# Layers 1 and 2 of a four-layer kernel reordered: sums finished on GpSimd and TensorE, fp32 turns, fewer filler matmuls

## The edit

The sums forward + backward + bonus of the denominators of layers 1 and 2 and of layer 1's numerator are made on GpSimd; layer 2's numerator on TensorE in one go; layer 3's denominator and numerator apart, the numerator behind layer 2's output matmuls. Both denominators of layers 1 and 2 go through one ln and exp. Gamma comes into the gate by a matmul with diag(gamma). GpSimd rounds the large weights in halves, and a part of the absolute sum is on VectorE. The rounded activations stay fp32 with the rounding constant in them, are turned as fp32, and the copy from PSUM takes the constant off. The root for the layer norm is on ScalarE. The fillers of layers 1 and 2 are cut, those of layer 2's second half from 30 matmuls to 10. Two of the four casts of layer 3's gate weights stand behind y8. In the part of the diff left out, x is loaded over ScalarE's queue, the down weights come in three transfers, and a few small operations at the start change places.

```diff
-
-ABS_PIECES = ((0, 0, CH * C), (1, 0, HID), (1, HID, 2 * HID), (2, 0, HID), (2, HID, 2 * HID))
+H_PIECES = ((0, HALF_C), (HALF_C, HC))
+
...
                     bonus_in, 1)
-            def ternary(i):
+            def add_back(l, k, n, signal):
+                pool.wait_ge(bonus_in, n)
+                pool.wait_ge((backed1, backed2)[l - 1], 1 + k)
+                nc.gpsimd.tensor_tensor(mix[:, l, :, k], mix[:, l, :, k], back[:, :, k, 0:TOK], ALU.add).then_inc(
+                    signal, 1)
+
+            def ternary(i, part=slice(None)):
                 pool.wait_ge(w_scale, i + 1)
-                nc.gpsimd.tensor_scalar(raw[i][:], raw[i][:], w_inv[:, i:i + 1], ROUND, ALU.mult,
+                nc.gpsimd.tensor_scalar(raw[i][:, part], raw[i][:, part], w_inv[:, i:i + 1], ROUND, ALU.mult,
                                         ALU.add).then_inc(w_round, 1)
             def inverse_root(i):
             nc.gpsimd.tensor_copy(idb[:], idf).then_inc(turns_done, 1)
...
             row_kv(1, k_rest[:])
             bonus_kv(0)
+            cap_bonus(1)
+            bonus_kv(1)
             pool.wait_ge(comb_split, 1)
-            bonus_kv(1)
+            cap_bonus(2)
             add_bonus(1, 0, 3 * CH)
             bonus_kv(2)
+            add_back(1, 0, 1, den_sum)
             add_bonus(2, 0, 4 * CH)
+            cap_bonus(3)
             bonus_kv(3)
+            add_back(2, 0, 2, den_sum)
             add_bonus(1, 1, 5 * CH)
+            add_back(1, 1, 3, num1_sum)
             ternary(0)
             pool.wait_ge(sumsq, 1)
...
             nc.gpsimd.tensor_tensor(s_(0, RR), s_(0, SS), half[:, 0:1], ALU.pow).then_inc(rms, 1)
             inverse_root(0)
-            ternary(1)
+            ternary(1, slice(0, HID))
+            ternary(1, slice(HID, 2 * HID))
             pool.wait_ge(sumsq, 2)
             inverse_root(1)
-
-            pool.wait_ge(h_gelu, 1)
-            ternary(2)
-
-            pool.wait_ge(h_var, 1)
-            link(nc.gpsimd.tensor_scalar(ln[:, 0:1], bn2[:, 1:2], L2_EPS, 1.0, ALU.add, ALU.mult))
-            nc.gpsimd.tensor_tensor(ln[:, 1:2], ln[:, 0:1], half[:, 1:2], ALU.pow).then_inc(h_std, 1)
+            pool.wait_ge(x_ready, 2)
+            pool.wait_ge(ld_vec, 16)
+            nc.gpsimd.tensor_tensor(x_b2[:], x[:], b2[:], ALU.add).then_inc(xb_ready, 1)
+            ternary(2, slice(0, HID))
+            ternary(2, slice(HID, 2 * HID))
+
             pool.wait_ge(h_sq, 2)
             link(nc.gpsimd.tensor_tensor(s_(2, SS), s_(2, SS), s_(2, SS2), ALU.add))
             inverse_root(2)
-
-            pool.wait_ge(x_ready, 2)
-            pool.wait_ge(h_quant, len(H_PIECES))
-            pool.wait_ge(ld_vec, 16)
-            nc.gpsimd.tensor_tensor(x_b2[:], x[:], b2, ALU.add).then_inc(xb_ready, 1)
...
+            weights_abs(0)
             tables_of(LN_EXP)
-            recip(1)
-            recip(2)
+            act_e.wait_ge(den_sum, 2)
+            recip(mix[:, 1:3, :, 0], mix[:, 1:3, :, 0])
+            weights_abs(1)
             tables_of(GELU)
-            weights_abs(0)
-            tanh_of_x(1)
-            copy_x()
+
+            act_e.wait_ge(down_done, 1)
+            nc.scalar.activation(t_tok[:], down_ps, ACT.Tanh, scale=0.5).then_inc(tanh_ready, 1)
+            nc.scalar.activation(x[:], down_ps, ACT.Copy).then_inc(x_ready, 1)
             square_y(1)
-            ternary_out(0, 0)
-            weights_abs(1)
-            copy_y(1)
+            ternary_out(0, 1)
             weights_abs(2)
-            tanh_of_x(2)
+            act_e.wait_ge(y_turned, 1)
+            nc.scalar.activation(y_t[:].rearrange("p c t -> p (c t)"), turn_y_ps, ACT.Identity,
+                                 bias=half[:, 2:3]).then_inc(y_copied, 1)
+            act_e.wait_ge(x_ready, 2)
+            nc.scalar.activation(t_tok[:], x[:], ACT.Tanh, scale=0.5).then_inc(tanh_ready, 1)
+            ternary_out(1, 2, slice(0, HID))
             square_y(2)
-            ternary_out(1, 0)
-            copy_y(2)
-            ternary_out(1, 1)
+            ternary_out(1, 3, slice(HID, 2 * HID))
             weights_abs(3)
-            weights_abs(4)
             for n in range(2):
...
                 nc.scalar.activation(hid[:, n * HALF:(n + 1) * HALF], z_t[:, n * HALF:(n + 1) * HALF], ACT.Gelu,
                                      scale=0.5).then_inc(h_gelu, 1)
             tables_of(LN_EXP)
-            recip(3)
-            tables_of(GELU_TANH)
+            act_e.wait_ge(h_var, 1)
+            link(nc.scalar.activation(ln[:, 0:1], bn2[:, 1:2], ACT.Ln, bias=half[:, 4:5]))
+            nc.scalar.activation(ln[:, 1:2], ln[:, 0:1], ACT.Exp, scale=-0.5).then_inc(h_std, 1)
+            ternary_out(2, 4, slice(0, HID))
             for n in range(2):
                 act_e.wait_ge(h_norm, n + 1)
                 w = HALF + n
                 nc.scalar.activation(hid_sq[:, n * HALF:n * HALF + w], hid[:, n * HALF:n * HALF + w], ACT.Square,
                                      scale=HID ** -0.5, accum_out=s_(2, (SS, SS2)[n])).then_inc(h_sq, 1)
-            ternary_out(2, 0)
...
-            def unrounded(dst, src, signal):
-                nc.vector.tensor_scalar(dst, src, ROUND, QMAX, ALU.subtract, ALU.min).then_inc(signal, 1)
+            def rounded(i, dst, src, signal):
+                nc.vector.tensor_scalar(dst, src, s_(i, SCALE), ROUND, ALU.mult, ALU.add).then_inc(signal, 1)
             def apply_gate(l):
...
-            backs = sent(scan_back(1, 0))
+            scan_back(1, 0)
             weigh(0)
-            after(backs)
-            add_back(1, 0, 1).then_inc(den_sum, 1)
             scan_forward(2, 0)
             weigh(1)
+            dve.wait_ge(den_sum, 1)
+            scan_back(2, 0)
             weigh(2)
-            dve.wait_ge(den_sum, 1)
-            backs = sent(scan_back(2, 0))
             scan_forward(1, 1)
-            after(backs)
-            add_back(2, 0, 2).then_inc(den_sum, 1)
-            backs = sent(scan_back(1, 1))
-            dve.wait_ge(bonus_in, 3)
-            after(backs)
-            link(add_back(1, 1, 3))
+            scan_back(1, 1)
+            scan_forward(2, 1)
+            dve.wait_ge(out_scale, 2)
             gate(1)
-            scan_forward(2, 1)
-
-            dve.wait_ge(gate_turned, 1)
-            dve.wait_ge(ld_vec, 16)
-            nc.vector.tensor_tensor(gate_gamma[:], gate_ps[1], gamma, ALU.mult).then_inc(gg_ready, 1)
+            scan_back(2, 1)
             weight_scale(0)
-
+            dve.wait_ge(ld_w[1], 16)
+            nc.vector.tensor_reduce(wsum[:, 4:5], raw[1][:, HID:2 * HID], AX.X, ALU.add,
+                                    apply_absolute_value=True).then_inc(w_abs_dve, 1)
+
+            def half_of(a, n):
+                return a[:, n * HALF:(n + 1) * HALF]
             apply_gate(1)
-            dve.wait_ge(gg_ready, 1)
-            link(nc.vector.scalar_tensor_tensor(y_gam[:], t_tok[:], 1.0, gate_gamma[:], ALU.add, ALU.mult))
+            nc.vector.scalar_tensor_tensor(y_gam[:], t_tok[:], 1.0, gate_gamma_ps, ALU.add, ALU.mult).then_inc(
+                gam_ready, 1)
+            dve.wait_ge(gam_ready, 1)
             link(peak(0, y_gam[:]))
...
-            link(rounded(0, y_gam[:]))
-            unrounded(y_q[:], y_gam[:], y_quant)
+            rounded(0, y_r[:], y_gam[:], y_quant)
             dequant(0)
-            for c in range(CH):
-                back_of(2, c, 1).then_inc(back2_done, 1)
+            gate(2)
+            scan_forward(3, 0, (0,))
             dve.wait_ge(out_done, 1)
             dve.wait_ge(dq_ready, 1)
             dve.wait_ge(x_ready, 1)
             nc.vector.scalar_tensor_tensor(x[:], out_ps[1], s_(0, DQ), x[:], ALU.mult, ALU.add).then_inc(x_ready, 1)
-            dve.wait_ge(num2_sum, 1)
-            gate(2)
+            scan_forward(3, 0, (1,))
             apply_gate(2)
             dve.wait_ge(y_ready, 2)
-            weight_scale(1)
             link(peak(1, y_tok[2][:, 0:C]))
             link(nc.vector.tensor_scalar(s_(1, STEP), s_(1, PEAK), L2_PEAK_MIN, 1.0 / QMAX, ALU.max, ALU.mult))
             scale_of(1)
-            dve.wait_ge(sumsq, 2)
             dve.wait_ge(y_turned, 1)
-            link(rounded(1, y_tok[2][:, 0:C]))
-            unrounded(y_q[:], y_tok[2][:, 0:C], y_quant)
+            rounded(1, y_r[:], y_tok[2][:, 0:C], y_quant)
+            scan_forward(3, 1, (0,))
+            dve.wait_ge(y_turned, 2)
+            dve.wait_ge(out_done, 1)
+            nc.vector.tensor_scalar(y_t[:].rearrange("p c t -> p (c t)"), turn_y_ps, ROUND, QMAX, ALU.subtract,
+                                    ALU.min).then_inc(y_copied, 1)
             dequant(1)
-            dve.wait_ge(den_sum, 2)
-            scan_back(3, 0)
-            scan_forward(3, 0)
-
-            def half_of(a, n):
-                return a[:, n * HALF:(n + 1) * HALF]
+            scan_forward(3, 1, (1,))
             for n in range(2):
                 dve.wait_ge(z_done, n + 1)
                 dve.wait_ge(ld_b1, 16)
```

(157 more changed lines are left out.)

121 lines of the change are left out of this document (60 added, 61 removed).

## What the kernel has to compute

```python
# gate of every layer, with its own w and u
num = nf + nb - ekv + euk * vf          # forward scan, backward scan, bonus
den = df + db - ek + euk
base = sigmoid(r) * (num / maximum(den, 1e-08))
out = base * (0.8 + 0.2 * tf)
# layers 1 and 2: quantised linear layers
def act_quant(x):
    scale = 127.0 / clip(max(abs(x), axis=-1), 1e-05)
    return clip(round(x * scale), -128.0, 127.0) / scale
def weight_quant(w):
    scale = 1.0 / clip(mean(abs(w)), 1e-05)
    return clip(round(w * scale), -1.0, 1.0) / scale
def bitlinear158(x, w, b):
    return einsum('bsd,od->bso', act_quant(rms_norm(x)), weight_quant(w)) + b
# layer 2: bitlinear158 (256 -> 1024), silu, gelu, layer_norm, bitlinear158 (1024 -> 256)
```

## Baseline

| | before |
|---|---|
| time, median of 3 runs | 69.55 us (69.46 to 69.75) |
| the profiled execution, its own time | 69.74 us |
| its span, slowest core (8 cores: 65.9 to 68.0) | 68.0 us |
| busy PE / DVE / ACT / POOL | 54.8 / 51.0 / 36.8 / 20.3 us |
| filler matmuls in the trace | 132 passes, 19.5 us |
| mean granted TensorE clock, this core | 0.900 |

### Profiler output for the unedited kernel

How to read it: one execution, slowest core, us unless ns; L and a number is a source line. 1 busy time by engine, 2 the same in 40 slices (tenths; PEclk the granted TensorE clock), 3 DMA queues, 4 the chain that set the end, 5 groups by cost and what they waited for, 6 DMA issues and landing times.

```text
span 68.0 us, 1112 instructions; the slowest of 8 cores (65.9 to 68.0 us)
## 1 busy us (share of the span) xinstructions
PE 54.8 (81%) x380; PEld 47.4 (70%) x380; DVE 51.0 (75%) x137; ACT 36.8 (54%) x72; POOL 20.3 (30%) x37
## 2 busy tenths in 40 slices
PE   3999999999999978669910870599999996899640
PEld 3998899898858847548700250599999995688520
DVE  0069976838999998895899399996961928998920
ACT  3445891963392896863349996800299905315000
POOL 5208400079667404500680000397001460000000
PEclk9999999999999999999995555555599999999999
DMA  0868999999999999999999810000000000000002
GB/s 0 202 88 212 275 305 279 274 349 327 368 344 238 395 379 381 299 246 294 323 318 313 285 58 10 0 0 0 0 0 0 0 0 0 0 0 10 0 0 77
DMA packets 2841, 11.30 MB, mean 166 GB/s; under 512 B 460, under 2 KB 1020, under 8 KB 2068
## 3 DMA queue, kind: packets, MB, share of 16 engines
q1 hardware_dynamic: 2692, 11.19, 53.6%
q10 hardware_dynamic: 144, 0.05, 0.3%
HBM read 11.10 MB, written 0.13 MB: 165 GB/s over the span
## 4 chain that ended last, share of the span: by engine, by line
PE 58%; DVE 23%; ACT 8%; issue 5%; POOL 3%; DVEq 0%; ACTq 0%
PE ps L894 20%; PE ps L921 10%; PE ps L1062 8%; DVE back L571 4%; POOL raw L327 3%; PE ps L1113 3%; PE ps L1051 3%; DVE mix L567 2%; DVE act L861 2%; ACT L493 2%; DVE wg L627 2%; DVE z_t L790 2%; ACT w21q L411 2%; PE ps L906 1%; DVE h L712 1%
## 5 line engine op out<-in xcount | busy, mean ns | idle before, releaser
L894 PE MATMUL ps<-ones 128*128 128x128 f32 x132 | 19.5, 305 | 1.2 <-DVE ones L636 1.0
L894 PEld LDWEIGHTS ps<-ones 128*128 128x128 f32 x132 | 18.2, 218 | 1.7 <-DVE ones L636 1.0
L571 DVE TENSOR_TENSOR_SCAN back<-row,ps 128x255 f32<-128x255 f32 x16 | 10.0, 662 | 0.0
L327 POOL TENSOR_SCALAR raw<-raw,w_inv 128x2048 f32<-128x2048 f32 (+1 forms) x3 | 4.6, 1545 | 16.3 <-DVE w_inv L598 16.3
L921 PE MATMUL ps<-y,up_w 128*128 128x128 f32 (+1 forms) x52 | 7.1, 285 | 0.0
L921 PEld LDWEIGHTS ps<-y,up_w 128*128 128x128 f32 (+1 forms) x52 | 6.1, 186 | 0.5 <-issue 0.2
L941 PE MATMUL ps<-dn_w,h 128*128 128x256 f32 (+1 forms) x26 | 6.3, 391 | 0.0
L567 DVE TENSOR_TENSOR_SCAN mix<-ps,row 128x128 f32<-128x128 f32 x16 | 5.9, 402 | 0.0
L941 PEld LDWEIGHTS ps<-dn_w,h 128*128 128x128 f32 (+1 forms) x26 | 4.7, 189 | 1.3 <-issue 0.3
L419 ACT ACTIVATE w_abs_out<-raw 128x1024 bf16<-128x1024 f32 (+1 forms) x5 | 4.8, 963 | 0.1
L1062 PE MATMUL ps<-mix,wide 128*128 128x128 f32 x8 | 2.7, 441 | 2.5 <-DVE back L571 2.5
(11 more groups left out here) (179 smaller groups left out, 115.9 us busy)
## 6 DMA issues: line engine op xcount, KB each, us to landing
raw<-in_l_w SPq DMA_DIRECT2D x2, 1024.0 KB, 16.0
gate_raw<-in_w_gate SPq DMA_DIRECT2D x2, 1024.0 KB, 25.1
rows<-in_rows_in SPq DMA_DIRECT2D x1, 1024.0 KB, 21.4
lin_raw<-in_w_lin SPq DMA_DIRECT2D x1, 1024.0 KB, 27.7
dn_w<-in_w_dn SPq DMA_DIRECT2D x1, 896.0 KB, 12.3
up_w<-in_w_up SPq DMA_DIRECT2D x1, 688.0 KB, 7.6
dn_w<-in_w_dn SPq DMA_DIRECT2D x1, 640.0 KB, 9.9
up_w<-in_w_up SPq DMA_DIRECT2D x1, 512.0 KB, 9.2
```

The source lines that it names most:

```text
L327: nc.gpsimd.tensor_scalar(raw[i][:], raw[i][:], w_inv[:, i:i + 1], ROUND, ALU.mult, ALU.add).then_inc(w_round, 1)
L571: return nc.vector.tensor_tensor_scan(back[:, c, k, 0:T - 1][:, ::-1], row[:, c, k, 1:T][:, ::-1], decay(l, c, T - 1), 0.0, ALU.add, ALU.mult)
L894: nc.tensor.matmul(ps[:, bank, 0:P], ones[:], ones[:], start=True, stop=True)
```

## Forecast, written ahead of the run

Two serial stretches were taken as the bound: layer 2's first weight rounding, and TensorE's sums and fillers. Terms -3.2 -2.7 -2.5 +0.3 +0.7 +1.3 = -6.1, less 0.7 for unseen waits, gave 64.2 us, 8 in 10 between 62.2 and 67.3.

## Measured

Change in run time: -8.5%.

| | before | after |
|---|---|---|
| time, median | 69.54 us (69.46 to 69.75) | 63.67 us (63.62 to 64.00) |
| the profiled execution, its own time | 69.74 us | 64.00 us |
| its span, slowest core | 68.0 us | 61.9 us |
| busy PE / DVE / ACT / POOL | 54.8 / 51.0 / 36.8 / 20.3 us | 47.1 / 48.4 / 35.1 / 22.1 us |
| filler passes, busy | 132, 19.5 us | 70, 12.4 us |

The ratio of the times is 0.9151 with a 95% interval of 0.9103 to 0.9200: 5.9 us faster.

The account below looks back on a forecast made before the run.

Parts of the forecast that it names:

- 3.2 us between layer 1's output and layer 2's matmuls: Early weight scale, rounding by halves, no unrounding pass and gate 2 off the chain start layer 2's matmuls 3.2 us sooner.
- 2.7 us for half the sums and 2.5 for the fillers: Layer 2's second half, TensorE: six sums instead of 12 save 2.7 us, ten fillers instead of 30 save 2.5.
- VectorE's own path keeps up: Layer 2's second half: without the wait for squares and GpSimd's root, VectorE keeps up with the shortened TensorE queue.
- layer 1's chain before tanh stays the same: Layer 1, ahead of tanh: the change leaves this chain's time as it was.
- the fp32 turns: Turning the rounded activations as fp32 costs 0.3 us.
- the numerator's sums between the output matmuls and the turns of x: Layer 3's numerator sums there take 12 passes, 1.3 us at full clock, of which about 0.7 shows.
- the two casts behind y8: Two weight casts of 0.68 us move behind y8 and delay layer 3's gate products by about 1.3 us.
- 0.7 more for waits unseen: Whole kernel: 0.7 us taken off the forecast gain for new waits not seen.
- The rival by the clock: Half clock through layer 2's end and layer 3: some 5 us longer, about 70.3 us with a layer 1 fall; slower: 0.07.

## Looking back

### Why the direction, the size and most of the steps came out, and where they did not

**The main cause.** The time fell from 69.5 to 63.7 us because TensorE's queue of sums and filler matmuls, between layer 2's GELU and its output matmuls, stopped being the chain, and because the values that it turns next came earlier as well. From the first sum for layer 3's gate to the turns of the rounded activations the slowest core took 12.43 us before and 6.63 after (the other seven 10.96 to 11.62, and 6.62 to 6.64). Before, 24 passes of sums (5.49 us) and 60 passes of fillers (7.11 us) stood in TensorE's in-order queue, and the rounded values waited for the turns; after, 12 passes and 20 passes end 1.15 us ahead of the values. With the ten fillers made thirty again and nothing else, the changed kernel took 67.7 us instead of 63.7, with VectorE's rounding at the same moment (46.67 against 46.53) and the turns 3.2 us later. The second part of the gain is 3.4 us between layer 1's output and layer 2's first matmul, from weights that are rounded while layer 1 still runs and from less work of VectorE on the way. About 3.2 us are paid back at other places.

**It was not the fillers by themselves.** With nothing but the fillers cut, the kernel before gained 0.3 us (69.16 against 69.45). The next wait stood right behind: ScalarE made layer 3's reciprocal and a 1.28 us table load first, the squares and the sign of the weights after, and both the rounding and the copies waited for them. TensorE then stood 2.84 us, and its granted clock fell to 0.5 once more behind the turns, so that the output matmuls took 1.87 us instead of 1.03. With ScalarE's order changed too, the same kernel took 67.35 us, 2.1 less than before. The other way round, the changed kernel with ScalarE's old order lost 0.85 us. The gains do not add: each opens only as far as the next wait.

The traces show what shortened the values' own path. VectorE's rounding began 9.2 us after the first sum before, and 6.0 after. Before, VectorE stood 2.05 us for the squares and 0.52 us for the layer norm's root on GpSimd, and its first normalising pass took 1.88 us beside GpSimd's rounding of the weights; after, both waits are gone, and the pass takes 1.42 us with GpSimd's rounding already done at 41.63. These are 3.0 of the 3.2 us.

**Step: 3.2 us between layer 1's output and layer 2's matmuls.** Right in its direction and near in size. The stretch went from 6.80 to 3.40 us, 3.4 less. (The terms listed for it add up to 3.25 us, so to matmuls at 34.0; the forecast wrote 34.3 and took its 3.2 from there. They began at 34.76, from a layer-1 result that was 0.6 us later.) With the weight scale made late and the weights rounded in one pass again, the changed kernel took 65.8 us, 2.1 more, and VectorE read the matmuls' result 1.8 us later. Between layer 1's output and this reading the whole change saves 2.95 us (7.85 to 4.90), so three fifths of it come from the weights made early and in halves; these two were not run apart. The rest is the dropped unrounding pass and the gate made ahead, which were not run apart either. Of the 1.8 us, 1.1 are VectorE's: its 256-element rounding took 1.48 us beside GpSimd's pass over the weights and 0.35 us without it. In both traces with the long one it ended 0.15 us behind the end of GpSimd's pass (35.07 behind 34.92 in the kernel before, 34.89 behind 34.74 with the late scale), as if it had waited for that pass. The Trainium skill, "GPSIMD Engine Reference", section 1 (Specifications), says that GpSimd's SBUF interfaces are shared with VectorE, with contention when VectorE's instruction is in a two-port mode or has two SBUF inputs. The trace agrees as to the stretching, 1.48 against 0.35 us; it does not show the mode.

**Step: 2.7 us for half the sums and 2.5 for the fillers.** The direction was right, and the size of the fillers was not. The sums took 2.72 us instead of 5.49. The ten fillers were put at half clock, 4.6 us, but took 2.76, because TensorE's full clock was granted again at 43.4 us in the changed kernel, 2.9 us after the sums began; before it was granted at 49.5, 6.2 us after they began. (The forecast read the half clock of before as 37 to 49 us; the profile has it from 35.8 to 49.5.) No run shows what sets this moment: on the other cores of the changed kernel the ten fillers took up to 4.05 us. The step "VectorE's own path keeps up" failed: of the 1.8 us that TensorE needed less than forecast, 1.15 are now a wait for VectorE. Together the stretch fell by 5.8 us instead of 5.2. The early clock of the changed kernel did not decide this: the stretch took 6.62 to 6.64 us on all eight cores, also on the one with fillers of 4.05 us, where they end just as VectorE's values come.

**Step: "layer 1's chain before tanh stays the same".** Wrong by 0.6 us at layer 1's output. The tanh started at 26.09 instead of 25.16: the weight total and the six gate and gamma matmuls now stand among the last down matmuls of layer 0 on TensorE, and the whole down stretch began 0.5 later. Then VectorE's new 1.20 us sum of absolute values held the gate until 26.94. With a constant in place of this sum the gate started 0.44 us sooner after the turns and the kernel took 63.5 instead of 63.7, which the measurement can't tell from nothing.

**Steps: what is paid back.** The stretch with the fp32 turns grew by 0.26 us (0.3 forecast), that with the numerator's sums between the output matmuls and the turns of x by 0.78 (0.7), that with the two casts behind y8 by 0.99 (1.3). Not in the sum was 0.51 us between the turns of x and y8: gate 3 and one cast now stand on VectorE ahead of layer 3's product, and VectorE is the chain there.

**How near the number came.** The two gains were forecast at 8.4 us and measured 9.2. What is paid back was forecast at 2.3 us with 0.7 more for waits unseen; the two that were unseen, at layer 1's output and ahead of y8, took 1.1 us, and the whole 3.2. The 0.7 stood for no named wait, so that 3.0 came near 3.2 is in part luck.

**The rival by the clock.** That the clock would stay at half did not come about in the changed kernel: one fall, from 33.2 to 43.4 us, on the slowest core. The kernel with only the fillers cut shows that a fall at the output matmuls can happen; there it cost them 0.8 us. The 5 us of the rival were seen in no run, and its 70.3 us holds 1.1 more than 64.2 and 5, for a fall in layer 1 that it gives no price.

**Open.** The halved sums, the dropped second pass on activations and the layer norm's root on ScalarE were not run one by one.

### What to carry to other kernels

A filler matmul is free only while the queue of fillers ends before the data of the next real matmul is there; compare the end of the fillers with the end of the values, in the timeline. Before cutting them, follow the same values one wait further: if another engine is late as well, the cut turns into an idle TensorE and perhaps a lower clock, and gains little (here 0.3 us) until that engine's order is mended too. On such a serial chain, look for work that needs no activations (weight scales, weight rounding, table loads) and put it where the chain is on another engine.

### What the runs showed of the hardware that was not expected

- With ten fillers, whether the clock fell about layer 2's output matmuls went with TensorE's gap between the fillers and the turns, but not with that alone. In the kernel before with only its fillers cut, seven cores with gaps of 2.64 to 2.85 us fell to 0.5 and the eighth, with 2.44, did not. With ScalarE's order changed too, three cores with 1.63 to 1.80 us fell and five with 0.60 to 1.27 did not. In the changed kernel, with at most 1.16 us, none did. A second gap stood ahead of the output matmuls, on the slowest core 0.56 us in the first two kernels and 0.34 in the third. The fall came late: at about 55.1 us on the slowest core of the first, whose long gap had ended at 54.11.
- A table load on ScalarE took 1.28 us, and the next activation began 0.01 us after it (45.31 behind 44.02 + 1.28). The Trainium skill, "ScalarE: Activation LUTs", section "What ACT_TABLE_LOAD costs", states about 1283 ns for the load, with which the trace agrees, and about 1380 ns of draining beside it, which no gap in these rows shows.
